# Loading the first four units' attention stacks inside the projection stage, in a four-layer vision tower on one core

**Trace summary.** The page is one execution under the profiler, slowest core; times in us unless marked ns, Lnnn a source line. Parts: engine busy times, 40 slices in busy tenths (PEclk is TensorE's granted clock), DMA queues, the critical chain, the costliest instruction groups (busy, mean ns, idle before and its releaser), DMA issues. The chain is left out here.

```text
span 3455.3 us, 48318 instructions
## 1 busy us (share of the span) xinstructions
PE 2492.4 (72%) x13164; PEld 1406.5 (41%) x13165; DVE 1824.6 (53%) x4471; ACT 1043.5 (30%) x1906; POOL 544.1 (16%) x495
## 2 busy tenths in 40 slices
PE   5588868767528387878799995744597368888697
PEld 3233335544315123333466673423365233333354
DVE  2477745532235378877455553896122436666442
ACT  3255542211012034444322211112132224544343
POOL 0000000140130234444100000332401300000111
PEclk9799988788759668787899997876699586998898
DMA  6322103022233311110000002000211251221000
GB/s 199 95 57 51 40 22 123 26 71 75 63 120 88 91 25 38 37 37 19 25 1 1 0 1 98 0 0 20 77 61 47 75 146 29 50 46 31 4 0 25
DMA packets 137642, 174.09 MB, mean 50 GB/s; under 512 B 20102, under 2 KB 120118, under 8 KB 136470
## 3 DMA queue, kind: packets, MB, share of 16 engines
q1 hardware_dynamic: 111702, 143.94, 14.8%
q0 software_dynamic: 13824, 16.93, 1.8%
q10 hardware_dynamic: 11968, 11.54, 1.0%
HBM read 108.21 MB, written 64.05 MB: 50 GB/s over the span
## 5 line engine op out<-in xcount | busy, mean ns | idle before, releaser
L1092 ACT ACTIVATE stage_E<-stage_S 128x513 f32<-128x513 f32 x800 | 470.6, 600 | 573.8 <-PE stage_S L931 294.2
L874 PE MATMUL stage_slot<-layer_KS,layer_QS 96*128 96x512 bf16 x768 | 351.7, 459 | 201.0 <-DVEq L950 80.2
L1004 DVE TENSOR_REDUCE stage_mx<-stage_slot 128x1 f32<-128x512 f32 x512 | 327.9, 686 | 66.2 <-PE stage_slot L874 61.2
L931 PE MATMUL stage_S<-layer_QS,layer_KS 104*128 104x257 bf16 (+1 forms) x1536 | 324.0, 303 | 18.5 <-ACT stage_E L1092 14.1
L844 PE MATMUL stage_AV<-stage_E,layer_VG 128*32 128x257 f32 (+1 forms) x3072 | 281.9, 456 | 14.8 <-ACT stage_E L1092 13.9
L2261 PE MATMUL stage_gu<-stage_xT,FW 128*128 128x342 f32 x816 | 255.4, 457 | 0.0
L874 PEld LDWEIGHTS stage_slot<-layer_KS,layer_QS 96*128 96x128 bf16 x768 | 79.7, 104 | 425.9 <-DVE stage_mx L1004 140.7
L1000 DVE CUSTOM_DVE_ANT_0 stage_scr<-stage_slot,stage_G 128x512 f32<-128x512 f32 x256 | 172.3, 687 | 58.9 <-PE stage_slot L874 34.9
L931 PEld LDWEIGHTS stage_S<-layer_QS,layer_KS 104*128 104x128 bf16 x1536 | 133.6, 104 | 153.8 <-issue 61.0
L2261 PEld LDWEIGHTS stage_gu<-stage_xT,FW 128*128 128x128 f32 x816 | 156.0, 193 | 68.6 <-issue 3.5
L301 PE MATMUL stage_tr<-ident,stage_ln_xn 114*128 114x114 f32 x144 | 33.1, 406 | 208.0 <-DVE stage_ln_xn L226 207.9
(11 more groups left out here) (300 smaller groups left out, 4009.1 us busy)
## 6 DMA issues: line engine op xcount, KB each, us to landing
layer_VG<-v_rows SPq DMA_DIRECT2D x48, 256.0 KB
stage_xs<-x_slots SPq DMA_DIRECT2D x44, 256.0 KB, 2.8
y_slots<-stage_ys ACTq DMA_DIRECT2D x44, 256.0 KB, 2.2
x_slots<-stage_zero SPq DMA_DIRECT2D x1, 10240.0 KB, 33.2
layer_QS<-q_parts SPq DMA_DIRECT2D x48, 192.4 KB
layer_KS<-k_parts SPq DMA_DIRECT2D x48, 192.4 KB
v_rows<-layer_vs SPq DMA_DIRECT2D x32, 228.0 KB
FW<-in_L_w SPq DMA_DIRECT2D x3, 2304.0 KB, 20.6
```

The lines of the kernel that those rows point to most:

```text
L874: e.matmul(ps[0:qn, :], QS[w1][0:R0, j, q0:q0 + qn], KS[w1][0:R0, j, K0:K0 + 512], start=True, stop=True).then_inc(slot_ready, 1)
L931: m = e.matmul(tile[0:cn, W0 + h0:W0 + h0 + hw], KS[w][0:R1, j, c0:c0 + cn], QS[w][0:R1, j, h0:h0 + hw], start=True, stop=True)
L1004: e.tensor_reduce(mx[0:qn, i, j, 0:1], ps[0:qn, :], AX.X, ALU.max).then_inc(slot_used, 1)
L1092: e.activation(E[(r * NC + c) % 2 * GH + j][0:cn, :], S2[(r * N2 + s) % 2][0:cn, W0:W0 + T], ACT.Exp, scale=HD ** -0.5).then_inc(e_ready, 1)
```

**Timings so far.**

| What | Value |
|---|---|
| median of 3 runs | 3442.72 us |
| lowest and highest | 3434.38 and 3458.68 us |
| the profiled execution's own time | 3457.1 us |
| its span | 3455.3 us |
| granted TensorE clock, mean over the span | 0.833 |
| busy share: PE, DVE, ACT, POOL | 72%, 53%, 30%, 16% |
| from 66 to 84 us (third batch of the first projection): DMA share, GB/s | 0.54, 145 |
| from 84 to 108 us (fourth batch): DMA share, GB/s | 0.60, 161 |
| from 108 to 132 us (loads): DMA share, GB/s | 0.55, 153 |
| from 108 to 132 us: busy time of PE, DVE, ACT, POOL | 0.00 us each |
| hot copies (L531) in the whole kernel | 12, each 1891 ns at the median |
| ACT idle before a batch of the first projection, waiting for PE | 6.3 us |

**Task.**

```python
# h: (4, 513, 256); four layers, each attention + feed-forward, with residuals
h = _L0_tok_ref(x, ...)                   # softmax attention, 16 heads of 16
h = concat([cls_tok, h], axis=1)          # 512 -> 513 tokens
h = h + _L0_attn_ref(_layernorm(h), ...)  # linear attention
h = h + _L0_ffn_ref(_layernorm(h), ...)   # experts
h = h + _L1_attn_ref(_layernorm(h), ...)  # softmax attention, rotary + ALiBi
h = h + _L1_ffn_ref(_layernorm(h), ...)   # experts
h = h + _L2_attn_ref(_layernorm(h), ...)  # attention in segments of 4
h = h + _L2_ffn_ref(_layernorm(h), ...)   # experts
h = h + _L3_attn_ref(_layernorm(h), ...)  # softmax attention, 4 KV heads
h = h + _L3_ffn_ref(_layernorm(h), ...)   # ternary weights
# each of the three softmax attentions:
q, k, v = project(x)                       # the stage that the change touches
w = softmax(q @ k.T * scale + bias)        # the stage behind it
out = project(w @ v)
```

**Change tried.** The loads of the first four units move into the loop of the sync program: in the third and fourth batch (b = 2 and 3) it issues one unit's `load_qk` behind the store of the Q parts and one behind the store of the K parts, for the two units of batch b - 2, and in the third batch also the two calls of `load_v`. Ahead of them it waits for the stores of batches 0 to b - 2 alone. The loop over the batches, which was a hardware loop, is written out in the sync program and in ScalarE's. ScalarE's four copies of hot rows move from the start of the stage into the fourth batch, one ahead of each of its four Q and K blocks.

```diff
--- before.py
+++ after.py
@@ -525,15 +525,16 @@
 
                 @block.scalar
                 def _(e):
-                    e.wait_ge(hot_in, 32)
                     r0, r1 = ks.R0, ks.R0 + ks.RA
-                    for w in range(ks.NW):
-                        e.activation(ks.KS[w][r0:r1, :, :], ks.hot[r0:r1, :, :].to_broadcast([ks.RA, GH, T]), ACT.Copy)
                     e.wait_ge(attn_loaded[layer], 48)
                     if not rope:
                         e.sem_inc(q_used, 2)
-                    with e.Fori(0, B) as b:
+                    for b in range(B):
+                        if b == B - 1:
+                            e.wait_ge(hot_in, 32)
                         for n in range(4):
+                            if b == B - 1:
+                                e.activation(ks.KS[n][r0:r1, :, :], ks.hot[r0:r1, :, :].to_broadcast([ks.RA, GH, T]), ACT.Copy)
                             r, m, qk = n % 2, n % 2, n // 2
                             u = 4 * b + n
                             if rope:
@@ -607,35 +608,41 @@
                     hot, over_rows = ks.hot, ks.over_rows
                     e.dma_start(hot[ks.R0:ks.R0 + ks.RA, :, :], a["hot"][P - ks.R0 - ks.RA:P - ks.R0]).then_inc(hot_in, 16)
                     e.dma_start(over_rows[:, :], a["over_rows"]).then_inc(hot_in, 16)
-                    with e.Fori(0, B) as b:
-                        def stack_out(qk):
-                            dst = (QSD, KSD)[qk]
-                            e.wait_ge(p3_ready, 2 + 4 * b + 2 * qk + 2)
-                            e.sem_inc(begun, 1)
-                            e.wait_ge(p2_ready, 4 * b + 2 * qk + 2)
-                            e.wait_ge(p1_ready, 4 * b + 2 * qk + 2)
-                            for s in range(NPART):
-                                e.dma_start(dst[:, :, s].rearrange("m b p t -> b p m t")[b],
-                                            parts[qk][s][:, :, :]).then_inc(parts_out[qk], 16)
-
+
+                    def stack_out(b, qk):
+                        dst = (QSD, KSD)[qk]
+                        e.wait_ge(p3_ready, 2 + 4 * b + 2 * qk + 2)
+                        e.sem_inc(begun, 1)
+                        e.wait_ge(p2_ready, 4 * b + 2 * qk + 2)
+                        e.wait_ge(p1_ready, 4 * b + 2 * qk + 2)
+                        for s in range(NPART):
+                            e.dma_start(dst[:, :, s].rearrange("m b p t -> b p m t")[b],
+                                        parts[qk][s][:, :, :]).then_inc(parts_out[qk], 16)
+
+                    def value_out(b, n):
+                        q0, qn = QCH[n]
+                        e.wait_ge(v_used, 2 + (NV + 1) * b + n + 1)
+                        e.dma_start(VD.rearrange("m b t c -> b t m c")[b, q0:q0 + qn],
+                                    vs[n][0:qn, :].rearrange("p (m c) -> p m c", m=KB)).then_inc(values_out, 16)
+
+                    for b in range(B):
                         for what, n in ORDER:
                             if what == "qk" and n % 2:
-                                stack_out(n // 2)
+                                stack_out(b, n // 2)
                             if what == "v":
-                                q0, qn = QCH[n]
-                                e.wait_ge(v_used, 2 + (NV + 1) * b + n + 1)
-                                e.dma_start(VD.rearrange("m b t c -> b t m c")[b, q0:q0 + qn],
-                                            vs[n][0:qn, :].rearrange("p (m c) -> p m c", m=KB)).then_inc(values_out, 16)
-                    for r in range(2):
-                        e.wait_ge(parts_out[r], ks.parts_base + 2 * SLOT_DMA)
-                    ks.load_qk(e, 0, 0, 0)
-                    e.wait_ge(values_zero, ks.number + 1)
-                    e.wait_ge(values_out, ks.values_base + 16 * NV)
-                    ks.load_v(e, 0, 0)
-                    ks.load_qk(e, 0, 1, 1)
-                    ks.load_v(e, 0, 1)
-                    ks.load_qk(e, 1, 0, 2)
-                    ks.load_qk(e, 1, 1, 3)
+                                value_out(b, n)
+                            if b >= 2 and (what, n) == ("qk", 1):
+                                for qk in range(2):
+                                    e.wait_ge(parts_out[qk], ks.parts_base + (b - 1) * SLOT_DMA)
+                                ks.load_qk(e, b - 2, 0, 2 * (b - 2))
+                                if b == 2:
+                                    e.wait_ge(values_zero, ks.number + 1)
+                                    e.wait_ge(values_out, ks.values_base + 16 * NV)
+                                    ks.load_v(e, 0, 0)
+                            if b >= 2 and (what, n) == ("qk", 3):
+                                ks.load_qk(e, b - 2, 1, 2 * (b - 2) + 1)
+                                if b == 2:
+                                    ks.load_v(e, 0, 1)
                     if not ks.keep:
                         for r in range(2):
                             e.wait_ge(parts_out[r], ks.parts_base + B * SLOT_DMA)
```

**Forecast.** Where the change acts, the sync program's load issue was taken as the limit, no compute engine. Gains of 12 us in each layer without rotation and 22 us in the rotary one sum to 46 us: 3397 us, between 3368 and 3428.

**Outcome.** New time over old: 0.9900, so faster.

The changed kernel takes 3413.23 us in the median (3408.12 to 3421.12, five runs), against 3447.68 us (3434.38 to 3458.68, five runs) for the kernel before: 34.5 us less, a ratio of 0.9900 with a 95% interval of 0.9865 to 0.9934. The profiled execution has a span of 3411.4 us and a mean granted clock of 0.842.

A forecast was written before the change was run, and what follows sets the result against it.

The forecast's parts named there:

- faster by over 1%: Outcome case for the whole kernel's time: faster than before by over 1%; chance 0.63.
- within 1%: Outcome case for the whole kernel's time: within 1% of the kernel before; chance 0.33.
- The gap at the barrier: Between last batch and attention: the sync program's load issue, about 22.8 us a layer, mostly goes; gain about 18 us a layer.
- The start: Start of each projection stage: hot copies no longer hold ACT from 31.52 to 38.83 us; gain about 4 us a layer.
- The copies in the fourth batch: Last batch: one of four 1.89 us copies hides, three lengthen the ACT-DVE chain by 5.7 us in layers without rotation.
- The stores behind the loads: Third and fourth batch: about 2 MB more loads, with stores the fourth batch waits for behind them; cost 4 us a layer.
- the way to the other side: Fourth batch: loads crowd the stores, a stall of some 25 us in each layer eats the gain; about 3465 us.
- The rotary layer: Rotary layer: 18 + 4 - 4 and some 4 us because ALiBi tables no longer queue behind loads; gain 22 us.

**Why the prediction held in sum and missed in its terms.**

The time of 3413 us lay inside the forecast range of 3368 to 3428 us, and the direction was right, but the gain was 34.5 us where I had added up 46 us. The ratio, 0.9900 (0.9865 to 0.9934), lies on the line between the two cases that I had called likeliest, faster by over 1% and within 1%. One term of the sum was mis-sized by far the most; other terms were off as well, some of them the other way, and that the sum stayed in its range is in part luck. In the first layer the stage, from the issue of the hot rows' load to VectorE's first operation in the attention stage, got 4.4 us shorter: 15.7 us less at the barrier and 7.0 us less ahead of the fourth batch, against 18.3 us more within the fourth batch, 14.9 of them a wait for value stores.

**The gap at the barrier: right in kind, overrated in the rotary layer.** I said that the sync program's issue of four units' loads behind the last batch, some 22.8 us a layer, holds back the barrier, and that about 18 us of it would go. VectorE's idle time between its last value block and the attention stage fell from 25.00 to 9.27 us in the first layer, from 25.68 to 15.82 in the rotary one and from 26.53 to 9.15 in the last: by 43.0 us in all, where the forecast had 54. What is left in the first layer is the last load and the last three value stores behind it, whose issue took 6.38 us in place of 2.25; the prediction named their delay and gave it no size. In the rotary layer the sync program also waits, at the end of the stage, until its stores have landed. That wait is a line of its own among the waits of the sync program in the changed kernel, and the kernel before has none such:

```profile
SPq L649 <- DMA v_rows<-stage_vs: 7.5, 1, 7.5
```

So the last value stores, behind the last load, cost 7.5 us more there, and the prediction had no term for it.

**The start: underrated.** I gave it 4 us a layer, with PE's first matmul at 31.69 us as before. It came at 27.43 us in the first layer, because ScalarE lets PE begin, in the layers without rotation, only behind its own wait for the hot rows, and that wait moved into the fourth batch with the copies. Counted from the issue of the hot rows' load, the fourth batch starts 7.0, 7.5 and 4.4 us earlier in the three layers (by ScalarE's first activation of it, in the rotary layer by PE's first matmul).

**The copies in the fourth batch: overrated, for a reason not foreseen.** I charged 5.7 us in each of the two layers without rotation. Alone they do cost that kind of time: with ScalarE's part of the change alone the fourth batch of the first layer took 6.9 us longer, and these two layers' stages gained 2.2 us and lost 0.2 us in spite of the earlier start. In the whole change the fourth batch takes some 3.5 us longer in both layers, beyond the wait for the value stores: two of the three copies fall before or into that wait, which ends when the stores land. With the copies put back to the start the wait in the first layer was 17.01 us in place of 14.88, and from the start of the fourth batch on each stage took as long as in the whole change, within 0.5 us.

**The stores behind the loads: the step that failed.** I put down 4 us a layer for transfers that the fourth batch waits for. They cost 14.88, 6.54 and 14.41 us. All that my estimate had to go by was the mean share of 0.54 of the 16 DMA engines, as of one pool, and no sum led from it to 4 us. But in the wait the pool was far from full: from 96 to 102 us its share was 0.27, at 94 GB/s, and in the trace's packet records the number of packets under way stands at three or at six for most of that time. The loads that repeat one part over several groups of partitions, and the value stores of 114 and 57 rows, each keep only a part of the engines busy, and the stores stood behind such loads in one queue. This is shown by runs that moved the same bytes in the same order and changed only the cut: with each repeated load issued in pieces of 16 partitions the wait in the first layer fell from 14.9 to 8.7 us and the kernel took 3380.5 us; with the value stores cut to 112 + 2 and 48 + 9 rows alone, 11.2 us and 3387.6 us; with both, 3.0 us and 3373.8 us, with the engines full within the wait. Order has its part too: with the loads moved behind the value stores the wait was gone, but the loads came back at the end, and the kernel took 3400.3 us. By the Trainium skill, page DMA: Bandwidth & Descriptors, section Why a DMA increments its semaphore by 16 and not by 1, a transfer issued from the sync program runs on the largest number of engines up to 16 that divides the slowest dimension, of those above one, of both its sides. By that rule, as an estimate, a part repeated three times runs on three engines, one repeated twice on two, 114 rows on six and 57 rows on three. The traces agree as far as they reach: three and six packets under way in the wait, and never fewer than 16 once both are cut. Which engines took which transfer no run here shows.

The stall was also the way to the other side that I had named: some 25 us in each layer and about 3465 us. By the prediction's own terms such a stall gives 3460 us (3442.7 - 58 + 75). The stall came, at a quarter to three fifths of that size.

**The rotary layer: the sum came out by luck, its terms did not.** I had forecast 22 us. Its stage, taken to the first maximum with a bias, got 22.2 us shorter, but only 10.8 us of this lie before the barrier, with 6.5 us of wait for stores in them; 11.4 us, where I had 4 us, come behind it, since the bias tables no longer land behind the loads: VectorE waited 9.80 us for GpSimd's first bias in place of 21.20.

**The main cause.** The change made the kernel 34.5 us faster because the sync program issues one unit's loads in place of four units' between the last batch and the barrier, which took PE's idle time ahead of the three attention stages from 80.2 to 37.2 us, because each projection reaches its fourth batch 4.4 to 7.5 us sooner, and because the rotary tables land sooner. It gained no more because the loads hold up the value stores inside the batches, 35.8 us of waiting in all (14.88 + 6.54 + 14.41), and for 7.5 us at the end of the rotary stage, through transfers that use a part of the DMA engines. Neither part alone does it: the loads' part gave a ratio of 0.9969 (0.9944 to 0.9993), ScalarE's part one of 0.9986 (0.9963 to 1.0008), and the whole 0.9900 (0.9865 to 0.9934). What the cut of the loads would give in the kernel before, with nothing moved, stays open: there too, while the four units' loads ran, from 108 to 132 us, the DMA share was only 0.55, and for about a third of the time just three packets were under way.

**What to carry to other kernels.**

When transfers move from a barrier into a loop, ask which later transfers of the same queue the loop waits for, and put a price on them standing behind the new ones; a mean DMA share says that there is room in sum, not that these transfers can use it. Look at the share in the wait itself: here a wait with stretches at a share of 0.19 to 0.39 fell from 14.9 to 3.0 us by another cut of the transfers alone. What helps a wait at a full share no run here tried. Work that moves into the same stretch as a new wait can be free there, so the parts of such a change don't add up: here they made the three projection stages 6.8 and 11.2 us shorter by themselves, and 30.5 us together.

**What the runs showed of the hardware.**

More, smaller transfers were the faster ones here: the same loads as 36 transfers of a layer in place of 24, and the same value stores as ten a batch in place of five, let the queue move 365 GB/s within the wait in place of 160. The issue of transfers slows as well while the queue is held up: three value stores took the sync program 7.02 us behind the repeated loads, and 2.25 us in the fourth batch of the kernel before. The cost of the wait also goes on behind it: the granted clock of TensorE fell to 0.50 (1.2 GHz) while PE waited, from 102 to 108 us, and the eight value matmuls behind the wait took 6.66 us, at a granted clock of 0.57 from 108 to 116 us, where the same eight took 3.60 us in the batch before, in PE's timeline of the changed kernel:

```profile
75.87 3.60 PE L495 MATMUL stage_pv<-ATW,stage_xb 128*114 128x512 f32 x8
...
108.87 6.66 PE L495 MATMUL stage_pv<-ATW,stage_xb 128*114 128x512 f32 x8 [15.21 <-DVE layer_vs L574]
```
